# Joining instructions over two banks, softmax and gelu in pairs, and the output stage inside the scan block

## The edit

VectorE weighs the values (L1043), adds v_0 (L1057), gates the hidden layers (L1079) and adds the experts (L1088) in one instruction over two PSUM banks, where it had two. The two banks of a pair of experts are one tile, and ScalarE has one gelu for both; pairs of experts go in rounds 0, 1, 2, 4, 5, 6, 8, 9, 10 of a body. The softmax of rounds u and u+1 is done at once, every second round, over tiles of twice the size; so the products and scores run four rounds ahead, not three. The v of a chunk is copied to a hidden tile, not to exp_x. The output stage is no longer a block of its own: its first chunks are loaded, multiplied, turned and copied in the last rounds of the scan, in buffers of the scan (gates, left, exp_xt, both).

```diff
         z_sq = scan.enter_context(nc.sbuf_tensor("z_sq", [P, GL, HD + 1], mybir.dt.bfloat16))
-        score = [nb(f"score{j}", [P, GL, LANES]) for j in range(2)]
-        s_max = [nb(f"s_max{j}", [P, GL]) for j in range(2)]
-        s_exp = [nb(f"s_exp{j}", [P, GL, LANES]) for j in range(2)]
-        s_sum = [nb(f"s_sum{j}", [P, GL]) for j in range(2)]
-        s_inv = [nb(f"s_inv{j}", [P, GL]) for j in range(2)]
+        score = nb("score", [P, 2, GL, LANES])
+        s_max = nb("s_max", [P, 2, GL])
+        s_exp = nb("s_exp", [P, 2, GL, LANES])
+        s_sum = nb("s_sum", [P, 2, GL])
+        s_inv = nb("s_inv", [P, 2, GL])
         ms = [nb(f"ms{j}", [P, GL]) for j in range(2)]
         r_rms = [nb(f"r_rms{j}", [P, GL]) for j in range(2)]
         both = nb("both", [P, G, C])
         exp_xt = nb("exp_xt", [P, KC, TOK])
         exp_x = nb("exp_x", [P, G, C])
-        hidden = [nb(f"hidden{j}", [P, TOK]) for j in range(4)]
-        gate_all = [nb(f"gate_all{j}", [P, TOK]) for j in range(GATES)]
+        hidden = [nb(f"hidden{j}", [P, 2, TOK]) for j in range(2)]
+        v_out = hidden[1][:, :, :].rearrange("p h (g c) -> p (h g) c", c=C)
+        gates = nb("gates", [P, GATES, TOK])
+        gate_all = [gates[:, j, :] for j in range(GATES)]
         left_loaded = [sem(f"left_loaded{u}") for u in range(LEFTS)]
         x_stored = [sem(f"x_stored{u}") for u in range(UNROLL)]
...
         T_BANK, Z_BANK, V_BANKS, H, Y = 0, 1, (2, 3), (4, 5), (6, 7)
...
+        v_in = [gates[:, 2 * u:2 * u + 2, :].rearrange("p a (g c) -> p (a g) c", c=C) for u in range(OUT_UNROLL)]
+        part_in = left[0:OUT_UNROLL]
+        qv = [both, left[OUT_UNROLL]]
+        proj_n, proj_t = (exp_xt[:, j, :].rearrange("p (k c) -> p k c", k=KC) for j in range(2))
+        proj_loaded, proj_turned, proj_copied = sem("proj_loaded"), sem("proj_turned"), sem("proj_copied")
...
-        EXPERT_ROUNDS = UNROLL - 2
+        UP_ROUNDS = [u for u in range(UNROLL) if u % 4 != 3]
+        assert 2 * len(UP_ROUNDS) == N_EXP
...
+        h_pair = ps47[:, 0:2 * TOK]
+        def hidden_pair(e):
+            return hidden[UP_ROUNDS[e // 2] % 2][:, :, :].rearrange("p h t -> p (h t)")
...
+        def softmax_of(i, u):
+            return UNROLL // 2 * i + (u + 1) // 2
...
+                body(BODIES - 1, False, True)
+                sp.wait_ge(up_ready, N_EXP * BODIES)
+                sp.dma_start(proj_n, w_proj.rearrange("(o p) c -> p o c", p=P)).then_inc(proj_loaded, 16)
+                sp.wait_ge(part_stored, 16 * (BODIES - 1))
+                for u in range(OUT_UNROLL):
+                    sp.wait_ge(gated_ready, N_ROUTED * (BODIES - 1) + GATES + 2 * u + 2 + GATES)
+                    load_v(0, u)
+                    sp.wait_ge(left_free, LEFTS + UNROLL * (BODIES - 1) + LEFTS + u + 1)
+                    load_part(0, u)
                 sp.wait_ge(part_ready, BODIES + 1)
                 sp.dma_start(part_dram[:, (BODIES - 1) * G:BODIES * G, :], exp_x[:, :, :]).then_inc(part_stored, 16)
-                sp.wait_ge(part_stored, 16 * (BODIES + 1))
...
                 def a_round(i, u, last):
-                    if not last or u + 3 < UNROLL:
-                        pool.wait_ge(prod_ready, UNROLL * i + u + 4)
                     if not last or u + 4 < UNROLL:
+                        pool.wait_ge(prod_ready, UNROLL * i + u + 5)
                         add_sides(i, u + 4)
-                    if not last or u + 2 < UNROLL:
-                        pool.wait_ge(share_ready, UNROLL * i + u + 3)
-                    if not last or u + 4 < UNROLL:
-                        relate(i, u + 4)
+                    if u % 2 and (not last or u + 2 < UNROLL):
+                        pool.wait_ge(share_ready, softmax_of(i, u + 2) + 1)
+                    if not u % 2 and (not last or u + 4 < UNROLL):
+                        pool.wait_ge(score_raw, UNROLL * i + u + 5)
+                    if not last or u + 5 < UNROLL:
+                        relate(i, u + 5)
+                    if last and u == UNROLL - 1:
+                        values_by_state(0, 1)
                     new_state(i, u)
+                    if last and u == UNROLL - 2:
+                        values_by_state(0, 0)
                     if not last or u + 1 < UNROLL:
                         inverse_rms(i, u + 1)
...
+                        values(0, 0)
+                        first_lane(0, 0)
+                other_lanes(0, 0)
+                values(0, 1)
                 turn(0, 3, 0)
                 rounds(pe, a_round)
+                pe.wait_ge(proj_loaded, 16)
+                pe.wait_ge(v_free, UNROLL * BODIES)
+                for k in range(KC):
...
@@ -893,12 +1039,12 @@
                     for j in range(ACT_TILES * LANES * MD):
                         o = prod_act[:, j, :]
                         ins = nc.scalar.activation(o, o, ACT.Copy,
-                                                   accum_out=score[u % 2][:, DVE_ROWS + j // MD, 1 + j % MD:2 + j % MD])
+                                                   accum_out=score[:, u % 2, DVE_ROWS + j // MD, 1 + j % MD:2 + j % MD])
                     ins.then_inc(score_act, 1)
                 def exp(i, u):
-                    act.wait_ge(score_shifted, UNROLL * i + u + 1)
-                    nc.scalar.activation(s_exp[u % 2][:, :, :], s_exp[u % 2][:, :, :], ACT.Exp, scale=HD ** -0.5).then_inc(score_exp, 1)
+                    act.wait_ge(score_shifted, softmax_of(i, u) + 1)
+                    nc.scalar.activation(s_exp[:, :, :, :], s_exp[:, :, :, :], ACT.Exp, scale=HD ** -0.5).then_inc(score_exp, 1)
                 def square(i, u):
...
+                def copy_product(i, u):
+                    n = OUT_UNROLL * i + u
+                    act.wait_ge(qv_turned, n + 1)
+                    if isinstance(i, int) and n == 0:
+                        act.wait_ge(v_free, UNROLL * BODIES)
+                    if not isinstance(i, int) or n >= 2:
+                        act.wait_ge(proj_ready, n - 1)
+                    nc.scalar.copy(both_t[u % 2][:, 0, :], ps[QT_BANKS[u % 2][0]][:, :])
+                    nc.scalar.copy(both_t[u % 2][:, 1, :], ps[QT_BANKS[u % 2][1]][:, :]).then_inc(qv_copied, 1)
                 def copy_values(i):
-                    act.wait_ge(part_stored, 16 * i + 16)
+                    act.wait_ge(y_ready, i + 1)
                     act.wait_ge(v_formed, i + 1)
-                    for h in range(2):
-                        ins = nc.scalar.copy(exp_x[:, 2 * h:2 * h + 2, :].rearrange("p g c -> p (g c)"), ps[H[h]][:, :])
-                    ins.then_inc(v_copied, 1)
+                    nc.scalar.copy(hidden[1][:, :, :].rearrange("p h t -> p (h t)"), h_pair).then_inc(v_copied, 1)
                 def gelu(i, e):
-                    act.wait_ge(up_ready, N_EXP * i + e + 1)
-                    to = hidden_of(e)[:, :] if e < N_SHARED else ps[H[e % 2]][:, :]
-                    nc.scalar.activation(to, ps[H[e % 2]][:, :], ACT.Gelu).then_inc(hidden_ready, 1)
+                    act.wait_ge(up_ready, N_EXP * i + e + 2)
+                    if UP_ROUNDS[e // 2] == 1:
+                        act.wait_ge(v_stored, 16 * i + 16)
+                    to = hidden_pair(e) if e < N_SHARED else h_pair
+                    nc.scalar.activation(to, h_pair, ACT.Gelu).then_inc(hidden_ready, 2)
                 def a_round(i, u, last):
-                    if u % 2 and (not last or u + 2 < UNROLL):
+                    if u % 4 == 1:
                         exp(i, u + 2)
-                    for e in experts_of(u - 1):
+                    for e in experts_of(u - 1)[::2]:
                         gelu(i, e)
-                    if not u % 2 and (not last or u + 2 < UNROLL):
+                    if u % 4 == 3 and (not last or u + 2 < UNROLL):
                         exp(i, u + 2)
                     if not last or u + 3 < UNROLL:
                         copy_turned(i, u + 3, 1)
-                    if not last or u + 3 < UNROLL:
-                        sum_scores(i, u + 3)
...
+                def products_for_dve(i, u, start=False):
                     n = UNROLL * i + u
-                    if u == 1 and isinstance(i, int) and not last:
+                    if start and u > 1:
                         dve.wait_ge(score_raw, n)
                     else:
-                        wait_past(dve, z_ready, n - 1)
...
+                def largest(i, u, alone=False):
+                    n = UNROLL * i + u + (0 if alone else 1)
                     dve.wait_ge(score_raw, n + 1)
                     dve.wait_ge(score_act, n + 1)
-                    nc.vector.tensor_reduce(s_max[u % 2][:, :], score[u % 2][:, :, :], AX_X, ALU.max).then_inc(score_max, 1)
+                    nc.vector.tensor_reduce(s_max[:, :, :], score[:, :, :, :], AX_X, ALU.max).then_inc(score_max, 1)
...
-                    nc.vector.tensor_tensor(a, a, s_inv[u % 2][:, :].unsqueeze(2).broadcast_to([P, GL, MD]),
```

(166 more changed lines are left out.)

246 lines of the change are left out of this document (98 added, 148 removed).

## The computation

```python
def _combine(left, right, W):                      # LANES = 4, hd = 64
    q = left.reshape(B, T, LANES, hd)
    k = right.reshape(B, T, LANES, hd)
    v = ((left + right) @ W).reshape(B, T, LANES, hd)
    scores = jnp.einsum('btld,btmd->btlm', q, k) * hd ** (-0.5)
    att = jax.nn.softmax(scores, axis=-1)
    z = jnp.einsum('btlm,btmd->btld', att, v)
    z = _rms_norm(z) / denom                       # denom = 1 + lane
    return left + z.reshape(B, T, C)

def _pscan2(x, W, identity):                       # 12 doublings of d for T = 4096
    d = 1
    while d < T:
        shifted = jnp.concatenate([ident, x[:, :-d]], axis=1)
        x = _combine(shifted, x, W)
        d *= 2
    return x

# attention part
q = _pscan2(xn @ W_up.T, W, identity); v = xn @ W_v.T
Y = q * v @ W_proj.T
# experts: 2 shared, 16 routed, the 4 largest of 16 gated; E_DIM = 128
shared = sum_s gelu(xn @ shared_up[s].T) @ shared_down[s].T
routed = sum_r gate[:, r] * gelu(xn @ routed_up[r].T) @ routed_down[r].T
# result, with xn = _layernorm(x)
x + Y + shared + routed
```

## Where the time went without the edit

| | before |
|---|---|
| median of 3 runs | 3055.73 us (3055.1 to 3060.49) |
| profiled execution | 3058.17 us, span 3056.4 us |
| TensorE busy | 2694.6 us (88%) |
| VectorE busy | 2849.0 us (93%) |
| ScalarE busy | 2753.7 us (90%) |
| GpSimd busy | 1927.5 us (63%) |
| mean granted TensorE clock | 0.959 of full speed |
| DMA | 366.72 MB, mean 120 GB/s |

### Profiler output for the unedited kernel

The page is one execution under the profiler, slowest core; times in us unless marked ns, Lnnn a source line. Parts: engine busy times, 40 slices in busy tenths (PEclk is TensorE's granted clock), DMA queues, the critical chain, the costliest instruction groups (busy, mean ns, idle before and its releaser), DMA issues. The chain is left out here.

```text
span 3056.4 us, 57259 instructions
## 1 busy us (share of the span) xinstructions
PE 2694.6 (88%) x11580; PEld 2055.5 (67%) x11580; DVE 2849.0 (93%) x3568; ACT 2753.7 (90%) x15241; POOL 1927.5 (63%) x813
## 2 busy tenths in 40 slices
PE   8967989889998989898989989898989899898967
PEld 7855766666676666666666766676766667676656
DVE  6769999999999999999999999999999999999932
ACT  3337999999999999999999999999999999999951
POOL 1025676676667666666766676676666666766643
PEclk9988999999999999999999999999999999999989
DMA  6662343433435343443434343443434343434326
GB/s 219 195 178 73 92 130 104 117 117 96 130 81 145 87 131 104 115 120 103 129 90 136 85 134 97 117 118 107 124 104 118 97 127 98 130 99 122 91 102 239
DMA packets 129346, 366.72 MB, mean 120 GB/s; under 512 B 19760, under 2 KB 24128, under 8 KB 129088
## 3 DMA queue, kind: packets, MB, share of 16 engines
q1 hardware_dynamic: 123968, 347.17, 40.2%
q10 hardware_dynamic: 5120, 17.30, 1.4%
HBM read 216.02 MB, written 148.37 MB: 119 GB/s over the span
## 5 line engine op out<-in xcount | busy, mean ns | idle before, releaser
L721 POOL TENSOR_TENSOR r_rms<-ms,neg_half 128x16 f32<-128x16 f32 x192 | 653.8, 3405 | 419.3 <-ACT z_sq L915 419.3
L922 ACT ACTIVATE z<-z,r_rms 128x64 f32<-128x64 f32 x3072 | 753.2, 339 | 6.0 <-POOL r_rms L721 6.0
L915 ACT ACTIVATE z_sq<-z 128x65 bf16<-128x65 f32 x3072 | 741.3, 256 | 0.0
L811 PE MATMUL ps<-w_scan,both_t 128*128 128x256 f32 x3072 | 700.2, 381 | 0.7 <-ACT both_t L887 0.7
L1043 DVE TENSOR_TENSOR prod<-ps,s_exp 128x1536 f32<-128x1536 f32 x384 | 656.8, 1751 | 13.7 <-PE ps L811 7.5
L811 PEld LDWEIGHTS ps<-w_scan,both_t 128*128 128x128 f32 x3072 | 588.9, 192 | 82.7 <-ACT both_t L887 1.1
L915 ACT ACTIVATION_READ_ACCUMULATOR z_sq<-z 128x1 f32 x3072 | 611.8, 199 | 0.0
L833 PE MATMUL ps<-exp_xt,up_t 128*128 128x512 f32 x1152 | 557.2, 627 | 22.5 <-ACT exp_x L929 21.1
L895 ACT ACTIVATE prod_act<-prod_act 128x64 f32<-128x64 f32 x2304 | 553.2, 248 | 13.1 <-DVE prod_act L976 13.1
L730 POOL TENSOR_TENSOR both<-left,X 128x1024 f32<-128x1024 f32 x192 | 453.1, 2360 | 133.1 <-issue 81.7
L846 PE MATMUL ps<-down_t,hidden 128*128 128x256 f32 x2304 | 523.4, 379 | 0.0
(11 more groups left out here) (118 smaller groups left out, 3191.4 us busy)
## 6 DMA issues: line engine op xcount, KB each, us to landing
state<-X SPq DMA_DIRECT2D x404, 256.0 KB, 3.3
left<-state SPq DMA_DIRECT2D x384, 256.0 KB, 3.8
gate_all<-gate_dram SPq DMA_DIRECT2D x256, 256.0 KB, 4.4
xnt_dram<-xn_t ACTq DMA_DIRECT2D x16, 512.0 KB, 4.7
state<-ident_rows SPq DMA_DIRECT2D x16, 512.0 KB, 5.2
exp_xt<-xnt_dram SPq DMA_DIRECT2D x16, 512.0 KB, 4.6
v_dram<-exp_x SPq DMA_DIRECT2D x16, 512.0 KB, 4.6
exp_x<-in_L_attn_x_dram SPq DMA_DIRECT2D x16, 512.0 KB, 4.9
```

The lines of the kernel that those rows point to most:

```text
L721: pool.tensor_tensor(r_rms[u % 2][:, :], ms[u % 2][:, :], neg_half[:, :], ALU.pow).then_inc(rms_ready, 1)
L811: mm = pe.matmul(ps[V_BANKS[t // 2]][:, (t % 2) * C:(t % 2 + 1) * C], both_t[u % 3][:, k, t * P:(t + 1) * P], w_scan[:, k, :], start=(k == ...
L915: ins = nc.scalar.activation(z_sq[:, j, :], z[u % 2][:, j, :], ACT.Square, scale=(1 + j % LANES) * HD ** -0.5, accum_out=ms[u % 2][:, j:j ...
L922: ins = nc.scalar.activation(z[u % 2][:, j, 0:HD], z[u % 2][:, j, 0:HD], ACT.Copy, scale=r_rms[u % 2][:, j:j + 1])
```

## Measured

Run time went down by 2.2%.

| | before | after |
|---|---|---|
| median | 3055.51 us | 2990.49 us (2988.97 to 2990.93) |
| ratio | | 0.9783 (95% interval 0.9766 to 0.98) |
| span of the profiled execution | 3056.4 us | 2988.8 us |

What follows compares the result with a forecast made beforehand. The prediction took VectorE and ScalarE to bound the scan together, with VectorE setting the pace once ScalarE got below it. From 3055.7 us it took 67 for the scan and 23 for the tail: 2966 us, range 2935 to 3005.

Steps and rivals of the forecast that it cites:

- VectorE is busy 178.62 of 180 us, so it sets the pace: In the scan, VectorE was to set the pace, so its shorter work would save 16 x 4.2 = 67 us.
- a second bound: In the scan, ScalarE, busy 177.70 of 180 us, was said to bound the kernel together with VectorE.
- VectorE's 4.2 us a body: In a scan body, VectorE was to shed 4.2 us: 2.1 from joined instructions and 2.1 from halved softmax steps.
- The 33 joins: Per body, 12 weighs, 12 first additions, 8 gates and 1 expert addition joined, each saving 0.065 us: 2.1 us.
- The sum, reciprocal and shares of the softmax: Softmax steps halved in number: six times 0.63 us less about 0.28 for doubled widths, 2.1 us a body.
- the largest score, left out in every second round: Softmax step s_max, standing in gaps the next addition waits through anyway; leaving it out was to give nothing.
- ScalarE gets below VectorE: In the scan, ScalarE was to lose 5.1 us a body in table loads and about 3 in exps and gelus.
- The tail: At the change to the output stage, loads and first products within the last rounds were to save about 23 us.
- The way in which it could have been slower: Products waiting for left chunks, or TensorE for joined gates: 0.5 us a round, 96 us, about 3062 us; chance 0.04.

## Looking back

### Why the time came out near the prediction, and which step of it was wrong

The prediction gave 2966 us, range 2935 to 3005; measured were 2990.49 us. The direction and the range were right, the saving was put 25 us too high, and its main reason, that VectorE alone sets the pace, was wrong.

**The main cause.** Of the 67.6 us between the two profiles, 45 are the scan (a body of twelve rounds takes 166.0 us, not 169.0) and 22.6 the two ends. In the scan the cause is ScalarE's shorter work together with VectorE's. Pairing the softmax and the experts brings ScalarE's table loads from 10 to 6 a body, at 1283 ns each. Raised to 12 in the changed kernel by a swap of exp and gelu in three rounds, with no instruction of VectorE's changed, they took 101 us, more than the whole gain; taken out of the kernel before altogether (a copy in place of the gelu) they gave 39 us. VectorE's joined instructions without the joined gates, put into the kernel before, gave 3 to 4 us of the 21 that they save in VectorE's own work, and all of VectorE's joins, gates too, undone in the changed kernel cost 6 to 12 us of 29. So the kernel before could not use VectorE's joins. Nor does ScalarE's part suffice: without any table load, ScalarE 12 us a body lighter, the kernel before still took 167.1 us a body, so by these traces at most 1.9 of the 3.0 us can be ScalarE's alone, and the other 1.1 need VectorE's shorter work as well. What exactly six loads against ten are worth, and what the longer lead of products and scores does by itself, was not measured.

**The step "VectorE is busy 178.62 of 180 us, so it sets the pace" was wrong.** Part of that busy time was waiting. VectorE's addition of the pairs reads and writes SBUF alone; when GpSimd's addition of the new state is still running, it starts and is held until that ends: 950 ns free, 1172 on average before, 2.7 us a body. GpSimd adds the state when ScalarE has scaled z, and waited for that in 91 of 157 rounds. So ScalarE, busy 177.70 of 180 us, in most rounds set the time at which VectorE could go on, and what VectorE saved ahead of that point came back as a longer hold: with the joins alone in the kernel before, the pair addition went from 1172 to 1292 ns, 1.4 us a body for the 1.3 to be saved (by two traces, taken where the kernel before differed by 10.6 us). The prediction had named ScalarE as a second bound, but multiplied VectorE's saving by 16 bodies as if the hold would not change.

The Trainium skill, "SBUF — State Buffer", section "SBUF: two separate sides", says that VectorE and GpSimd share one pair of SBUF ports as an exclusive lock: a GpSimd instruction takes it, and so does, against one that reads SBUF, a VectorE instruction with two SBUF inputs; the first keeps it for its whole length, and the second is blocked. By that rule the hold ends with GpSimd's instruction, and the trace agrees for the state addition: each of the 104 pair additions held in the kernel before ended 0.80 to 0.83 us behind it. The instructions that read PSUM were not held. It does not agree for GpSimd's power: when that had started first, VectorE's products with two SBUF inputs ran beside it in 2.55 to 2.58 us, in 157 of 157 rounds of the kernel before.

**VectorE's 4.2 us a body.** The changed kernel got 3.0. By the distances of starts a join is worth 0.065 us, as predicted: two gates until the reciprocal 1.195 us, one 1.131; a weigh in two parts until a first addition right behind it 3.456, in one part 3.392. The 33 joins are the 2.1 us predicted. The sum, reciprocal and shares of the softmax gave about 2.3 us (2.1 predicted). Against them stand three things the prediction hadn't counted. First, where no small softmax step is left between them, the next instruction waits for the one before to drain: in the two rounds of a body without gates, softmax or expert addition the weigh starts 0.29 us later behind the scores, 0.6 us a body. Second, the largest score, left out in every second round, gives nothing there, as predicted, but at double width it moves the first addition back by 0.07 us in the six others, 0.4 us a body. Third, the pair addition is held 3.0 us a body, 0.3 more than before, and now nearly all of it is in the rounds that follow the shares (1.43 us on average there, 0.97 in the others): GpSimd waits for the shares, then does rel (1.82 us) and the state (2.18 us) in a row, longer than the weigh that they are meant to lie under.

**ScalarE gets below VectorE.** Right for the kernel after: ScalarE's work fell from 166.8 to 159.8 us a body, 7.0 where about 8 were forecast, and it has 6.2 us of room (173.26 of 180 us busy). With the gelu split in two again, 0.5 us a body more, the time did not move (0.9772 against 0.9783 of the time before). But the room depends on where the work lies. Six table loads more, 7.7 us against 6.2 of room, should have cost 1.5 us a body if only sums counted; with them, and with exp ahead of gelu in three rounds, a body took 6.4 us more, and VectorE's held instructions account for 6.6.

The Trainium skill, "ScalarE: Activation LUTs", section "What ACT_TABLE_LOAD costs", gives about 1283 ns a load, and the trace has a mean of 1283. It adds a drain of about 1380 ns for every switch to another set; none is seen here. In the kernel before, 1.32 us lie between the end of exp and the start of gelu:

```profile
2887.93 0.25 ACT L901 ACTIVATE s_exp<-s_exp 128x64 f32<-128x64 f32 x1
2888.20 1.28 ACT L935 ACT_TABLE_LOAD   x1
2889.50 1.07 ACT L935 ACTIVATE ps<-ps 128x512 f32<-128x512 f32 x2
```

**The tail.** 23 us were forecast for the overlap of the output stage with the last rounds, and 22.6 measured for the two ends together, but that is luck, as the overlap is about half of it. The last copy of v to the end got 33.5 us shorter and the start 10.9 longer; by the kernel's text that is one round more of products done at the start and saved at the end, which no run tested alone. With the output stage's loads and first products held back until the scan was over the kernel took 3001.44 us, so the overlap itself is worth 8 to 11 us. Of the 33.5 us, 10.9 are then the lead, 3.0 the shorter body and up to 11.3 the overlap; some 8 stay open.

**The way in which it could have been slower**, left chunks or TensorE waiting, did not come: from 480 to 2700 us VectorE has no wait for a left chunk, TensorE's matmuls wait for the joined gates 0.6 us at most, and VectorE waits for TensorE's values 2.1 us in all.

### What to carry to other kernels

An engine that is 99% busy is not shown to be the bound: compare the mean of each instruction with that of another of the same size, or with its own minimum, and take the difference as a wait for the engine that runs beside it. Where two engines are nearly full, count a gain only when both get shorter, and ask for each saving which wait ends last behind it. A shorter instruction on a third engine can shift the rounds so that something else is held; making GpSimd's state addition 1.5 us shorter (for one of four tiles only, which leaves out part of the result) cost 89 us.

### What the runs showed of the hardware

- A held VectorE instruction is recorded as busy: in the changed kernel the pair addition, 950 ns of work, was recorded as up to 2818 ns, with 0.0 us of idle time before it in the list. With twelve table loads in that kernel the shares of 258 ns were recorded as 547 on average.
- It goes both ways. GpSimd's power of 16 elements a partition takes 2.9 to 3.7 us when it starts first. With the state added for one tile of four it began inside VectorE's products in 130 of 155 cases, ended 2.76 us behind them there, and took 4541 ns on average over all. Started first, it runs beside the products, and they don't get longer (2.56 us).
- VectorE's reductions with one SBUF input and its instructions with a PSUM input were never held beside GpSimd: the score sums took 2553 ns in every kernel, the joined weigh 3354 to 3357.
